# The output projection of an attention block in high and low float32r parts

## The chip, the cores and the metric

The kernel runs on one core of a Trainium2 chip. The metric is the device time of one execution in microseconds (us), lower is better. TensorE multiplies matrices, VectorE and ScalarE read its results out of PSUM, GpSimd does small element-wise work and indirect gathers, and SyncE (SP) issues most of the DMA transfers.

## What is computed

Per sequence of 125 tokens of width 192 (128 sequences), the 87 tokens with the highest scores are kept. A transformer block follows: attention with 12 heads of 64, then a shared expert and three routed ones of which two count for each token. In short:

```python
h = top_k_tokens(x, scores(x))                       # 128 x 87 x 192, float32
q, k, v = split(layernorm(h) @ w_qkv)                # 192 -> 3 x 768
o = softmax(q k^T * 64**-0.5) @ v                    # 12 heads of 64
h = h + o @ w_out + b_out                            # 768 -> 192: the output projection
h = h + shared(layernorm(h)) + top-2-of-3 experts    # silu(x g) * (x u) @ down, 192 -> 384 -> 192
```

All inputs and the output are float32.

## The kernel before

The 128 sequences are worked in 32 groups of four (GB = 4). A group has 348 kept tokens: as columns in the layout with features on the partitions (128 x 348), or as three token tiles of 116 (NT = 3, TT = 116) in the other one. Each engine has its own program, written out by hand. Engines wait for each other by counting semaphores, so the order of work on an engine is the order of its code. The first two groups and the last ones are written out, the rest is a loop of the same step.

A step of group g has three parts on TensorE (`step`, line 525):
- Seven iterations (k = 0 to 6) that mix the attention of group g with the experts of group g-1: scores of a pair of heads (`scores`, line 427), transposes of the softmax weights (`transpose_p`, line 439), gate and up products of the experts (`gate_up`), and the weighing of v (`weigh_v`, line 448), which leaves one chunk of 128 features of the attention output in PSUM bank 3. In the last iteration the expert's down products (`down`, line 488) take the place of gate and up. Group 0 has no experts to mix in.
- The transposes of the next group's normalised tokens into banks 1 and 2 (`tokens_to_features`), the other eight down products, and the output projection of group g (`project_out`, line 507).
- The projections of the next group to q, k and v (`project`), mixed with the ranking of the group after it and the transposes for this group's experts.

Matmuls in float32r take operands that were rounded to fewer bits. Where full precision is wanted, a float32 value is kept as such a high part and the rest, the low part: `w_hi`, `w_lo`, `w_rest` for weights, `h_hi`, `h_lo` for the experts' hidden values, and for the down weights `w_down`, high and low side by side in 384 columns. In `down` the high hidden part meets all 384 columns, the low one the first 256. The output projection is in plain float32: six chunks of the attention output (`oT`, which lies over the queries in `qk`) against `w_o` (128 x 6 x 192), for three token tiles, 18 matmuls of 192 columns. Two tiles go to bank 3 and one to bank 0.

The six chunks leave PSUM in turn, even ones by ScalarE, odd ones and the last by VectorE (`out_features`, lines 644 and 879; the last is line 975). `residual` (line 900) on VectorE adds the projection and the input with its bias (`hb`) to `h2`; statistics, GpSimd's power for the standard deviation, and normalising follow. At the start, SP loads the weights in pieces, ScalarE copies them to high parts, and VectorE and GpSimd subtract for the low ones; raw pieces lie in memory that later holds other tiles.

The lines that set how the chunks leave and where the projection goes:

```python
wait(pe, S["oev_a" if k % 2 else "oev_d"], g, OC // 2, (k + 1) // 2)       # weigh_v, k > 0
...
dst = ps[0:TT, 3, t * D:(t + 1) * D] if t < NT - 1 else ps[0:TT, 0, 0:D]   # project_out
last = mm(dst, oT[:, c, TT * t:TT * (t + 1)], w_o[:, c, :], start=(c == 0), stop=(c == OC - 1))
```

Of the kernel before, what the change touches and what calls it, by code (L numbers as in the profile page):

```python
# [5 lines left out]
ALU = mybir.AluOpType  # L6
# [45 lines left out]
def audio_tower_kernel(nc, x, gamma, beta, tok_w, tok_b, w_qkv, w_out, b_out, sh_gate, sh_up, sh_down,  # L52
# [49 lines left out]
    with ExitStack() as ctx:  # L102
# [11 lines left out]
        w_o = sb("w_o", [128, OC, D])  # L114
# [33 lines left out]
        xT = sb("xT", [128, 4, TOK], F32R)  # L148
        yT = sb("yT", [128, 4, TOK], F32R)
        qk = sb("qk", [128, QK, TOK])  # L150
        oT = qk[:, 0:OC, :]
# [12 lines left out]
        with nc.sbuf_tensor("raw", [128, 2 * HC * TOK], F32) as raw:  # L164
# [3 lines left out]
        th_v = sb("th", [128, 4 * I])  # L168
        th = th_v[:, 0:4 * TOK].rearrange("p (r n) -> p r n", r=4)
# [20 lines left out]
        names = """ld_const ld_bias ld_w0 ld_w1 ld_w2 ld_x st_out ld_small  # L190
# [6 lines left out]
            s_pe snmx sexp srec pnm t_pe pte pv_pe oev_a oev_d wo_pe h2s  # L197
# [28 lines left out]
        def raw_piece(k):  # L226

            return raw_qkv[:, k, :, :] if k < 2 else th_v[:, :].rearrange("p (a n) -> p a n", a=2)
# [8 lines left out]
        def raw_down(m):  # L237

            e = EP[m][0]
            src = raw[:, e * RAW + 4 * I:(e + 1) * RAW] if e < NE - 1 else th_v[:, 0:IC * D]  # L240
            return src.rearrange("p (c d) -> p c d", c=IC)

# [12 lines left out]
        def _(sp):  # L255
# [9 lines left out]
            def load_piece(k):  # L265

                w = w_qkv[:, qkv_columns(k)]
                sp.dma_start(raw_piece(k)[:, 0, :], w[0:D1, :]).then_inc(S[f"ld_w{k}"], 16)
                sp.dma_start(raw_piece(k)[0:D2, 1, :], w[D1:D, :]).then_inc(S[f"ld_w{k}"], 16)
                sp.dma_start(raw_piece(k)[D2:2 * D2, 1, :], w[D1:D, :]).then_inc(S[f"ld_w{k}"], 16)  # L270
# [56 lines left out]
            sp.dma_start(w_o[:, :, :], w_out.rearrange("(c p) d -> p c d", p=128)).then_inc(S["ld_small"], 16)  # L327
            align_v(Group(None))

# [20 lines left out]
        def _(pe):  # L350
# [97 lines left out]
            def weigh_v(g, k, ranked=False):  # L448
# [6 lines left out]
                if k > 0:  # L455

                    wait(pe, S["oev_a" if k % 2 else "oev_d"], g, OC // 2, (k + 1) // 2)
# [49 lines left out]
            def project_out(g, nxt):  # L507
                wait(pe, S["oev_a"], g, OC // 2, OC // 2)
                wait(pe, S["oev_d"], g, OC // 2, OC // 2)
                wait(pe, S["sexp"], g, HU * UNITS, HU * UNITS)  # L510
                if g.reg is None and g.off == 0:
                    pe.wait_ge(S["ld_small"], 16)
                for t in range(NT):
                    dst = ps[0:TT, 3, t * D:(t + 1) * D] if t < NT - 1 else ps[0:TT, 0, 0:D]
# [736 lines left out]
```

## Time and profile before

| | us |
|---|---|
| median of three runs | 2239.57 (2239.53 to 2240.86) |
| the profiled execution's own time | 2239.39 |
| its span in the profile | 2237.6 |
| TensorE busy | 2171.4 (97%) |
| VectorE busy | 1676.1 (75%) |
| ScalarE busy | 1321.1 (59%) |
| GpSimd busy | 781.5 (35%) |
| mean granted clock of TensorE | 0.988 |

The profile records one execution. Times of records are counted from the start of the span. A matmul record is longer than its turn on the engine, since matmuls overlap in the pipeline, so what one costs in a row of many is the distance between starts. PE is TensorE's matmul, PEld its weight load, DVE VectorE, ACT ScalarE, POOL GpSimd, SP SyncE.

### The profile page before, as it was taken

To read this page: it belongs to the slowest core of one execution; us is meant where nothing else is said; L and a number is where in the kernel's file an instruction comes from. 1 tells how busy PE (TensorE), PEld (TensorE's weight loads), DVE (VectorE), ACT (ScalarE), POOL (GpSimd) and SP (SyncE) were. 2 spreads that over 40 slices of the span, in tenths; PEclk is the share of its full clock that TensorE was granted. 3 is DMA by queue.
4 is the path that set the end of the run, shared out by engine and by line. 5 is a ranking of instruction groups with operands and counts; after the bars stand their busy time and mean duration, and the time that the engine had idled before them with its cause. 6 is when DMAs were issued, how large, how long until landed. Compare 5 with 4: busy or idle time off the path is not lost.

```text
span 2237.6 us, 59539 instructions
## 1 busy us (share of the span) xinstructions
PE 2171.4 (97%) x18560; PEld 2072.3 (93%) x18560; DVE 1676.1 (75%) x5336; ACT 1321.1 (59%) x5147; POOL 781.5 (35%) x1179
## 2 busy tenths in 40 slices
PE   3799999999999999999999999999999999999997
PEld 3699999999999999999999999999999999999997
DVE  5587777787777777777777777777777777777765
ACT  4466555666555666555666555666555676555662
POOL 3133333433333333333333333333323333323323
PEclk9699999999999999999999999999999999999998
DMA  7011111001111011110011110011110011110000
GB/s 187 11 28 37 36 36 31 14 26 36 36 36 31 10 31 36 36 35 25 16 31 36 36 35 26 14 31 36 36 33 22 20 32 36 36 32 22 16 21 10
DMA packets 60803, 72.25 MB, mean 32 GB/s; under 512 B 14820, under 2 KB 46820, under 8 KB 60760
## 3 DMA queue, kind: packets, MB, share of 16 engines
q1 hardware_dynamic: 51544, 63.02, 10.4%
q0 software_dynamic: 9216, 8.69, 1.6%
q8 instruction: 23, 0.38, 0.1%
q14 instruction: 20, 0.16, 0.0%
HBM read 28.78 MB, written 8.55 MB: 17 GB/s over the span
## 4 chain that ended last, share of the span: by engine, by line
PE 95%; issue 1%; DMA 1%; ACT 1%; DVE 1%; POOL 0%; SPq 0%; POOLq 0%; DVEq 0%; ACTq 0%
PE ps L485 27%; PE ps L503 15%; PE ps L413 14%; PE ps L516 8%; PE ps L416 8%; PE ps L436 7%; PE ps L444 7%; PE ps L461 7%; PE ps L376 2%; PE ps L358 1%; DMA h<-in_x_dram,idx 1%; DMA qk<-in_L_ffn_router_w_dram 1%; ACT p L623 1%; PE ps L368 0%; POOL h L1115 0%
## 5 line engine op out<-in xcount | busy, mean ns | idle before, releaser
L1174 POOL TENSOR_TENSOR h_lo<-th,h_hi 128x348 fp32r<-128x348 f32 x384 | 356.5, 946 | 460.9 <-ACT h_hi L642 459.9
L623 ACT ACTIVATE p<-ps,nmx 87x87 f32<-87x87 f32 x1536 | 489.4, 337 | 12.5 <-DVE nmx L853 11.2
L485 PE MATMUL ps<-yT,w_hi 128*128 128x348 f32 x1536 | 495.5, 323 | 0.0
L485 PE MATMUL ps<-yT,w_rest 128*128 128x348 f32 x1536 | 369.6, 322 | 0.0
L503 PE MATMUL ps<-w_down,h_hi 128*116 128x384 f32 x1152 | 331.3, 343 | 0.0
L623 ACT ACTIVATION_READ_ACCUMULATOR p<-ps,nmx 87x1 f32 x1536 | 322.1, 210 | 0.0
L485 PEld LDWEIGHTS ps<-yT,w_hi 128*128 128x128 f32 x1536 | 291.7, 190 | 0.0
L1115 POOL DMA_INDIRECT h<-in_x_dram,idx x96 | 126.3, 1316 | 468.4 <-issue 435.6
L485 PE MATMUL ps<-yT,w_lo 128*128 128x348 f32 x768 | 277.0, 361 | 6.3 <-DVE th L875 4.4
L485 PEld LDWEIGHTS ps<-yT,w_rest 128*128 128x128 f32 x1536 | 269.5, 188 | 0.0
L503 PE MATMUL ps<-w_down,h_lo 128*116 128x256 f32 x1152 | 260.8, 281 | 0.0
L615 ACT ACTIVATE vt<-ps 116x384 f32<-116x384 f32 x160 | 78.8, 492 | 303.1 <-PE ps L416 303.1
L611 ACT ACTIVATE qk<-ps 128x348 f32<-128x348 f32 x288 | 133.0, 462 | 200.1 <-PE ps L413 200.1
L413 PE MATMUL ps<-xT,w_hi 128*128 128x348 f32 x768 | 245.4, 321 | 0.0
L630 ACT ACTIVATE pT<-ps 87x348 f32<-87x348 f32 x384 | 176.2, 459 | 100.6 <-PE ps L444 99.2
L861 DVE TENSOR_TENSOR p<-p,rsum 87x348 f32<-87x348 f32 x384 | 202.5, 527 | 13.2
L875 DVE SCALAR_TENSOR_TENSOR th<-th,ps 128x348 f32<-128x348 f32 x384 | 198.7, 517 | 14.1 <-PE ps L485 0.9
L503 PEld LDWEIGHTS ps<-w_down,h_lo 128*116 128x116 f32 x1152 | 204.1, 178 | 0.0
L444 PE MATMUL ps<-ident,p 87*87 87x87 f32 x1536 | 198.8, 253 | 3.8 <-ACT pT L630 3.8
L869 DVE SCALAR_TENSOR_TENSOR th<-th,ps 128x348 f32<-128x348 f32 x384 | 192.8, 502 | 8.9 <-ACT th L637 8.8
L853 DVE TENSOR_REDUCE nmx<-ps 87x8 f32<-87x696 f32 x192 | 168.3, 877 | 36.6 <-PE ps L436 36.4
L516 PE MATMUL ps<-w_o,qk 128*116 128x192 f32 x1152 | 194.3, 328 | 0.0
(127 smaller groups left out, 4529.0 us busy)
## 6 DMA issues: line engine op xcount, KB each, us to landing
v<-vt SPq DMA_DIRECT2D x64, 240.0 KB
xt<-in_x_dram SPq DMA_DIRECT2D x32, 336.0 KB
v<-vt SPq DMA_DIRECT2D x64, 144.0 KB
out_dram<-acc SPq DMA_DIRECT2D x32, 252.0 KB
v<-vt SPq DMA_DIRECT2D x64, 48.0 KB
v<-vt SPq DMA_DIRECT2D x64, 39.0 KB
v<-vt SPq DMA_DIRECT2D x64, 30.0 KB
h<-in_x_dram,idx POOLq DMA_INDIRECT x96, 4.0
```

Source lines behind the costliest of these rows:

```text
L413: last = mm(dst, w[:, 128 * c:128 * (c + 1)], xT[:, xk, :], start=(k == 0), stop=(k == 4))
L416: last = mm(dst, xT[:, xk, TT * t:TT * (t + 1)], w[:, c0:c0 + VH], start=(k == 0), stop=(k == 4))
L444: last = mm(ps[0:KEEP, 2, b * KEEP:(b + 1) * KEEP], p[:, u % 2, b, :], ident[0:KEEP, 0:KEEP], start=True, stop=True, is_transpose=True)
L485: last = mm(dst, w[:, c0:c0 + 128], yT[:, xk, :], start=(k == 0), stop=(k == 4))
L503: last = mm(dst[:, 0:cols], hs[:, e * IC + c, TT * t:TT * (t + 1)], w_down[:, e, c, 0:cols], start=(k == 0), stop=(k == 5))
L516: last = mm(dst, oT[:, c, TT * t:TT * (t + 1)], w_o[:, c, :], start=(c == 0), stop=(c == OC - 1))
L623: af(p[:, u % 2, b, :], ps[0:KEEP, u % 2, b * KEEP:(b + 1) * KEEP], ACT.Exp, scale=-1.0, bias=nmx[:, u // 2 % 2, u % 2, b:b + 1], accum_ou ...
L630: af(pT[:, u % 2, :, :], bank(2, KEEP, HU * KEEP).rearrange("q (a n) -> q a n", a=HU), ACT.Copy).then_inc(S["pte"], 1)
L861: v.tensor_tensor(p[:, u % 2, :, :], p[:, u % 2, :, :], rsum[:, u % 4, :].unsqueeze(2).to_broadcast([KEEP, HU, KEEP]), ALU.mult).then_inc( ...
L869: v.scalar_tensor_tensor(out=t, in0=t, scalar=1.0, in1=bank(GU0 + 2 * (c % 2), 128, TOK), op0=ALU.add, op1=ALU.mult).then_inc(S["silus"], 1)
L875: v.scalar_tensor_tensor(out=th[:, c % 4, :], in0=th[:, c % 4, :], scalar=0.5, in1=bank(GU0 + 2 * (c % 2) + 1, 128, TOK), op0=ALU.mult, op ...
L1174: q.tensor_tensor(h_lo[:, c, :], th[:, c % 4, :], h_hi[:, c, :].bitcast(F32), ALU.subtract).then_inc(S["h_los"], 1)
```

## The change

The output projection is done in float32r with high and low parts:
- `w_o` grows to 384 columns, high and low weights side by side. The raw w_out is loaded to memory of the first routed expert's raw weights, once GpSimd has split those. ScalarE makes the high part and VectorE the low part in group 0's step (`split_out`).
- The attention output gets a high part `o_hi` (over the queries) and a low part `o_lo` (over the keys, each chunk dead once its scores are made). ScalarE copies every chunk out of PSUM as the high part, and VectorE subtracts it from what is in PSUM. The copy of chunk k - 2 stands at the head of iteration k, its subtraction behind the experts' hidden values of that iteration. Each weighing of v waits for VectorE's subtraction of the chunk before.
- `project_out` has a high matmul of 384 columns and a low one of 192 in place of each matmul of 192, and its three tiles go to banks 0, 1 and 3. It waits for the next group's features to have left bank 1.
- `residual` adds two halves for each tile, with a wait between them.
- To make room, the second part of the third raw piece of w_qkv gets a tile that lies over `yT` (`raw_k`), and `th` shrinks.

```diff
-        w_o = sb("w_o", [128, OC, D])
+        w_o = sb("w_o", [128, OC, 2 * D], F32R)
...
+        with nc.sbuf_tensor("raw_k", [128, PIECE], F32) as raw_k:
+            pass
         yT = sb("yT", [128, 4, TOK], F32R)
+        with nc.sbuf_tensor("o_parts", [128, 2, OC, TOK], F32R) as o_parts:
+            pass
         qk = sb("qk", [128, QK, TOK])
-        oT = qk[:, 0:OC, :]
+        o_hi, o_lo = o_parts[:, 0, :, :], o_parts[:, 1, :, :]
...
+        raw_out = raw[:, RAW:RAW + OC * D].rearrange("p (c d) -> p c d", c=OC)
...
-            sp.dma_start(w_o[:, :, :], w_out.rearrange("(c p) d -> p c d", p=128)).then_inc(S["ld_small"], 16)
             align_v(Group(None))
+            sp.wait_ge(S["e_los_p"], 3)
+            sp.dma_start(raw_out, w_out.rearrange("(c p) d -> p c d", p=128)).then_inc(S["ld_small"], 16)
...
-                    wait(pe, S["oev_a" if k % 2 else "oev_d"], g, OC // 2, (k + 1) // 2)
+                    wait(pe, S["oev_d"], g, OC, k)
...
             def project_out(g, nxt):
-                wait(pe, S["oev_a"], g, OC // 2, OC // 2)
-                wait(pe, S["oev_d"], g, OC // 2, OC // 2)
+                wait(pe, S["oev_a"], g, OC, OC)
+                wait(pe, S["oev_d"], g, OC, OC)
                 wait(pe, S["sexp"], g, HU * UNITS, HU * UNITS)
+                if nxt:
+                    wait(pe, S["xev_d"], g + 1, 2, 1)
                 if g.reg is None and g.off == 0:
-                    pe.wait_ge(S["ld_small"], 16)
+                    pe.wait_ge(S["wo_hi"], 1)
+                    pe.wait_ge(S["wo_lo"], 1)
                 for t in range(NT):
-                    dst = ps[0:TT, 3, t * D:(t + 1) * D] if t < NT - 1 else ps[0:TT, 0, 0:D]
+                    dst = ps[0:TT, (0, 1, 3)[t], 0:2 * D]
                     for c in range(OC):
-                        last = mm(dst, oT[:, c, TT * t:TT * (t + 1)], w_o[:, c, :], start=(c == 0), stop=(c == OC - 1))
+                        tok = slice(TT * t, TT * (t + 1))
+                        mm(dst, o_hi[:, c, tok], w_o[:, c, :], start=(c == 0), stop=False)
+                        last = mm(dst[:, 0:D], o_lo[:, c, tok], w_o[:, c, 0:D], start=False, stop=(c == OC - 1))
...
# ScalarE
-                af(oT[:, c, :], bank(3, 128, TOK), ACT.Copy).then_inc(S["oev_a"], 1)
+                af(o_hi[:, c, :], bank(3, 128, TOK), ACT.Copy).then_inc(S["oev_a"], 1)
+
+            def split_out():
+                act.wait_ge(S["ld_small"], 16)
+                af(w_o[:, :, 0:D], raw_out, ACT.Copy).then_inc(S["wo_hi"], 1)
...
+                    if attn and k >= 2:
+                        out_features(g, k - 2)
                     if attn and k >= 1:
                         copy_pT(g, 2 * k - 2)
...
-                    if attn and k in (1, 3, 5):
-                        out_features(g, k - 1)
...
+                    if attn and not ffn and k == 3:
+                        split_out()
+                if attn:
+                    out_features(g, OC - 1)
...
# VectorE
-                wait(dve, S["pv_pe"], g, PH, c + 1)
-                v.tensor_copy(oT[:, c, :], bank(3, 128, TOK)).then_inc(S["oev_d"], 1)
+                wait(dve, S["oev_a"], g, OC, c + 1)
+                v.tensor_tensor(o_lo[:, c, :], bank(3, 128, TOK), o_hi[:, c, :].bitcast(F32),
+                                ALU.subtract).then_inc(S["oev_d"], 1)
+
+            def split_out():
+                dve.wait_ge(S["wo_hi"], 1)
+                v.tensor_tensor(w_o[:, :, D:2 * D], raw_out, w_o[:, :, 0:D].bitcast(F32), ALU.subtract).then_inc(S["wo_lo"], 1)
...
                 wait(dve, S["wo_pe"], g, 2, 1)
-                v.tensor_tensor(h2[:, 0:2, :], ps[0:TT, 3, 0:2 * D].rearrange("q (t d) -> q t d", t=2), hb[:, 0:2, :],
-                                ALU.add).then_inc(S["h2s"], 1)
+                v.tensor_tensor(h2[:, 0:2, :], ps[0:TT, 0:2, 0:D], hb[:, 0:2, :], ALU.add).then_inc(S["h2m"], 1)
+                wait(dve, S["h2m"], g, 2, 1)
+                v.tensor_tensor(h2[:, 0:2, :], ps[0:TT, 0:2, D:2 * D], h2[:, 0:2, :], ALU.add).then_inc(S["h2s"], 1)
                 wait(dve, S["wo_pe"], g, 2, 2)
-                v.tensor_tensor(h2[:, 2, :], ps[0:TT, 0, 0:D], hb[:, 2, :], ALU.add).then_inc(S["h2s"], 1)
+                v.tensor_tensor(h2[:, 2, :], ps[0:TT, 3, 0:D], hb[:, 2, :], ALU.add).then_inc(S["h2m"], 1)
+                wait(dve, S["h2m"], g, 2, 2)
+                v.tensor_tensor(h2[:, 2, :], ps[0:TT, 3, D:2 * D], h2[:, 2, :], ALU.add).then_inc(S["h2s"], 1)
...
-                    if attn and k in (3, 5):
+                    if attn and k >= 2:
                         out_features(g, k - 2)
+                    if attn and not ffn and k == 4:
+                        split_out()
```

VectorE's program at the head of an iteration of the loop, before. The rows are the maximum of the scores (L853), the experts' gated and hidden values (L869, L875), the copy of a chunk of the attention output (L881), and the reciprocal for the softmax (L859); an iteration without L881 is the same but for that row.

```order
L861 TENSOR_TENSOR p<-p,rsum 87x348
L813 BN_STATS lst<-h 116x6
L43 REGISTER_ALU
L853 TENSOR_REDUCE nmx<-ps 87x8
L43 REGISTER_ALU
L869 SCALAR_TENSOR_TENSOR th<-th,ps 128x348
L875 SCALAR_TENSOR_TENSOR th<-th,ps 128x348
L881 COPY qk<-ps 128x348
L43 REGISTER_ALU
L859 RECIPROCAL rsum<-psum 87x4
```

The same place after; here this stands in every iteration from k = 2 on.

```order
L883 TENSOR_TENSOR p<-p,rsum 87x348
L835 BN_STATS lst<-h 116x6
L43 REGISTER_ALU
L875 TENSOR_REDUCE nmx<-ps 87x8
L43 REGISTER_ALU
L891 SCALAR_TENSOR_TENSOR th<-th,ps 128x348
L897 SCALAR_TENSOR_TENSOR th<-th,ps 128x348
L903 TENSOR_TENSOR o_parts<-ps,o_parts 128x348
L43 REGISTER_ALU
L881 RECIPROCAL rsum<-psum 87x4
```

The copy has become a subtraction (L903) that also reads the high part, in the same place of the row, six times a group with the last where it was three.

VectorE's program around the residual, before: combining of the experts (L897), the residual (L903, L906), the statistics (L813, L818) and the copy of a result of the next projection (L846).

```order
L897 SCALAR_TENSOR_TENSOR acc<-ps,cw,acc 116x384 x2
L43 REGISTER_ALU x2
L903 TENSOR_TENSOR h<-ps,hb 116x384
L43 REGISTER_ALU
L906 TENSOR_TENSOR h<-ps,hb 116x192
L813 BN_STATS lst<-h 116x6 x3
L43 REGISTER_ALU
L818 BN_AGGR lmv<-lst 116x2 x3
L43 ISA
L846 COPY vt<-ps 116x384
```

And after:

```order
L924 SCALAR_TENSOR_TENSOR acc<-ps,cw,acc 116x384 x2
L43 REGISTER_ALU x2
L930 TENSOR_TENSOR h<-ps,hb 116x384
L932 TENSOR_TENSOR h<-ps,h 116x384
L43 REGISTER_ALU
L934 TENSOR_TENSOR h<-ps,hb 116x192
L936 TENSOR_TENSOR h<-ps,h 116x192
L835 BN_STATS lst<-h 116x6 x3
L43 REGISTER_ALU
L840 BN_AGGR lmv<-lst 116x2 x3
L43 ISA
L868 COPY vt<-ps 116x384
```

Two more additions (L932, L936) stand between the projection and the statistics.

## Rows read from the trace of the kernel before

**Rows 1.** The page: busy time, TensorE's granted clock in 40 slices, chain by line.
```profile
PE 2171.4 (97%) x18560; PEld 2072.3 (93%) x18560; DVE 1676.1 (75%) x5336; ACT 1321.1 (59%) x5147; POOL 781.5 (35%) x1179
...
PEclk9699999999999999999999999999999999999998
...
PE ps L485 27%; PE ps L503 15%; PE ps L413 14%; PE ps L516 8%; PE ps L416 8%; PE ps L436 7%; PE ps L444 7%; PE ps L461 7%; PE ps L376 2%; PE ps L358 1%; DMA h<-in_x_dram,idx 1%; DMA qk<-in_L_ffn_router_w_dram 1%; ACT p L623 1%; PE ps L368 0%; POOL h L1115 0%
```

**Rows 2.** Timeline of TensorE, a steady group: start us, us, line, operation, count [idle].
```profile
1036.12 0.41 PE L503 MATMUL ps<-w_down,h_hi 128*116 128x384 f32 x1
1036.37 0.40 PE L503 MATMUL ps<-w_down,h_lo 128*116 128x256 f32 x2
...
1043.23 6.01 PE L516 MATMUL ps<-w_o,qk 128*116 128x192 f32 x36
1048.94 0.47 PE L416 MATMUL ps<-w_lo,xT 128*116 128x384 f32 x1
...
1049.96 0.34 PE L416 MATMUL ps<-w_lo,xT 128*116 128x384 f32 x1
...
1051.71 0.34 PE L416 MATMUL ps<-w_lo,xT 128*116 128x384 f32 x1
```

**Rows 3.** Timeline of TensorE, 348 columns in the gate and up products.
```profile
999.95 0.32 PE L485 MATMUL ps<-yT,w_lo 128*128 128x348 f32 x1
...
1001.57 0.32 PE L485 MATMUL ps<-yT,w_lo 128*128 128x348 f32 x1
```

**Rows 4.** Timeline of TensorE, two runs of transposes; groups by form, their means.
```profile
1010.88 0.47 PE L444 MATMUL ps<-ident,p 87*87 87x87 f32 x4
...
1035.54 0.81 PE L376 MATMUL ps<-ident,xn 116*128 116x116 f32 x6
...
L444 PE MATMUL ps<-ident,p 87*87 87x87 f32 x1536 | 198.8, 253 | 3.8 <-ACT pT L630 3.8
...
L376 PE MATMUL ps<-ident,xn 116*128 116x116 f32 x384 | 52.2, 274 | 20.2 <-ACT xn L595 20.2
```

**Rows 5.** Timelines of TensorE and VectorE, the projection of group 0.
```profile
99.25 7.86 PE L516 MATMUL ps<-w_o,qk 128*116 128x192 f32 x36
106.82 0.47 PE L416 MATMUL ps<-w_lo,xT 128*116 128x384 f32 x1
...
99.41 1.10 DVE L837 TENSOR_TENSOR xT<-ps,xT 128x348 fp32r<-128x348 f32 x2 [0.74 <-ACT xT L605]
```

**Rows 6.** Timelines of VectorE, ScalarE and TensorE, iterations of a steady group.
```profile
1011.29 0.18 DVE L859 RECIPROCAL rsum<-psum 87x4 f32<-87x4 f32 x1 [0.45 <-ACT p L623]
...
1036.59 0.95 DVE L837 TENSOR_TENSOR xT<-ps,xT 128x348 fp32r<-128x348 f32 x2 [0.41 <-ACT xT L605]
...
1015.03 0.46 ACT L630 ACTIVATE pT<-ps 87x348 f32<-87x348 f32 x1 [0.72 <-PE ps L444]
...
1012.92 0.83 PE L461 MATMUL ps<-pT,v 87*64 87x87 f32 x16
```

**Rows 7.** Groups by form, ScalarE and VectorE: busy, mean ns | idle before.
```profile
L647 ACT ACTIVATE qk<-ps 128x348 f32<-128x348 f32 x96 | 44.3, 461 | 22.7 <-PE ps L461 22.7
...
L881 DVE COPY qk<-ps 128x348 f32<-128x348 f32 x96 | 49.5, 516 | 8.5 <-PE ps L461 5.0
```

**Rows 8.** Timelines of GpSimd and VectorE, behind the residual of a steady group.
```profile
1051.37 0.86 POOL L1107 TENSOR_TENSOR lrs<-lrs,neg_half 116x3 f32<-116x3 f32 x1
...
1052.78 0.56 DVE L846 COPY vt<-ps 116x384 f32<-116x384 f32 x1 [1.76 <-PE ps L416]
```

**Rows 9.** The chain that ended last, behind the last group's projection.
```profile
2192.04 0.37 DVE h L906
```

**Rows 10.** DMA issues (us to landing), and ScalarE and VectorE, start of the program.
```profile
w_o<-in_L_attn_w_out_dram SPq DMA_DIRECT2D x1, 576.0 KB, 7.8
...
90.28 0.46 ACT L630 ACTIVATE pT<-ps 87x348 f32<-87x348 f32 x1 [2.49 <-PE ps L444]
...
92.02 0.17 DVE L859 RECIPROCAL rsum<-psum 87x4 f32<-87x4 f32 x1 [1.24 <-ACT p L623]
```

More of the change, by code:

```diff
@@ L167, in audio_tower_kernel @@
         h_lo = sb("h_lo", [128, HC, TOK], F32R)
-        th_v = sb("th", [128, 4 * I])
-        th = th_v[:, 0:4 * TOK].rearrange("p (r n) -> p r n", r=4)
+        th_v = sb("th", [128, 4 * TOK])
+        th = th_v[:, :].rearrange("p (r n) -> p r n", r=4)
         raw_qkv = qk[:, :, :].rearrange("p c n -> p (c n)")[:, 0:4 * PIECE].rearrange("p (r a n) -> p r a n", r=2, a=2)
@@ L186, in audio_tower_kernel @@
         GU0 = 4
-        names = """ld_const ld_bias ld_w0 ld_w1 ld_w2 ld_x st_out ld_small
+        names = """ld_const ld_bias ld_w0 ld_w1 ld_w2 ld_x st_out ld_small wo_hi wo_lo
             c_ident c_mask c_neg c_gw c_bw c_s0 c_rw w_his w_los e_his e_los_d e_los_p e_rows ld_e0 ld_e1 ld_e2 ld_e3
@@ L196, in audio_tower_kernel @@
             xt_pe xev_a xev_d prj prj_a prj_d
-            s_pe snmx sexp srec pnm t_pe pte pv_pe oev_a oev_d wo_pe h2s
+            s_pe snmx sexp srec pnm t_pe pte pv_pe oev_a oev_d wo_pe h2m h2s
             yt_pe yev_a yev_d gate_pe up_pe tanhs silus hts h_his h_los dn_pe comb total
@@ L224, in audio_tower_kernel, with raw_piece @@
         CS = NE * NT
-        def raw_piece(k):
-            return raw_qkv[:, k, :, :] if k < 2 else th_v[:, :].rearrange("p (a n) -> p a n", a=2)
+        def raw_piece(k, part):
+            if k < 2:
+                return raw_qkv[:, k, part, :]
+            return th_v[:, 0:PIECE] if part == 0 else raw_k[:, :]
         RAW = 4 * I + IC * D
@@ L267, in load_piece @@
                 w = w_qkv[:, qkv_columns(k)]
-                sp.dma_start(raw_piece(k)[:, 0, :], w[0:D1, :]).then_inc(S[f"ld_w{k}"], 16)
-                sp.dma_start(raw_piece(k)[0:D2, 1, :], w[D1:D, :]).then_inc(S[f"ld_w{k}"], 16)
-                sp.dma_start(raw_piece(k)[D2:2 * D2, 1, :], w[D1:D, :]).then_inc(S[f"ld_w{k}"], 16)
+                sp.dma_start(raw_piece(k, 0), w[0:D1, :]).then_inc(S[f"ld_w{k}"], 16)
+                sp.dma_start(raw_piece(k, 1)[0:D2, :], w[D1:D, :]).then_inc(S[f"ld_w{k}"], 16)
+                sp.dma_start(raw_piece(k, 1)[D2:2 * D2, :], w[D1:D, :]).then_inc(S[f"ld_w{k}"], 16)
             def load_expert(e):
@@ L578, in split_weights @@
                 act.wait_ge(S[f"ld_w{k}"], 16 * 3)
-                af(w_hi[:, qkv_columns(k)], raw_piece(k)[:, 0, :], ACT.Copy)
-                af(w_rest[:, qkv_columns(k)], raw_piece(k)[:, 1, :], ACT.Copy).then_inc(S["w_his"], 1)
+                af(w_hi[:, qkv_columns(k)], raw_piece(k, 0), ACT.Copy)
+                af(w_rest[:, qkv_columns(k)], raw_piece(k, 1), ACT.Copy).then_inc(S["w_his"], 1)
             def split_experts(m):
@@ L727, in split_low @@
                 cols = qkv_columns(k)
-                v.tensor_tensor(w_lo[:, cols], raw_piece(k)[:, 0, :], w_hi[:, cols].bitcast(F32), ALU.subtract)
-                v.tensor_tensor(w_rest[D2:2 * D2, cols], raw_piece(k)[D2:2 * D2, 1, :],
+                v.tensor_tensor(w_lo[:, cols], raw_piece(k, 0), w_hi[:, cols].bitcast(F32), ALU.subtract)
+                v.tensor_tensor(w_rest[D2:2 * D2, cols], raw_piece(k, 1)[D2:2 * D2, :],
                                 w_rest[D2:2 * D2, cols].bitcast(F32), ALU.subtract).then_inc(S["w_los"], 1)
```

## The prediction

> **What bounds the kernel now.** I read the page first, then the chain, then TensorE's own timeline. TensorE is busy for 2171.4 of 2237.6 us, the granted clock is at nine tenths or full in every slice but the second and the last, and the lines that lead the chain that ended last are TensorE's [rows 1]. In a steady group nothing else ends a wait: from 1036.12 us on, matmul follows matmul into the next projections [rows 2]. So a microsecond of TensorE work saved or added in each of the 32 groups counts 32 times, and work of VectorE and ScalarE counts only where TensorE comes to wait for it. The output projection is 8% of the chain [rows 1].
>
> **TensorE, the term that decides.** Before, one group's projection is 18 float32 matmuls of 192 columns; the profile has each twice, so 36 records, and from its start to that of the next matmul it takes 1048.94 - 1043.23 = 5.71 us [rows 2], 317 ns for a matmul. After, each is replaced by two float32r matmuls: the high part of the attention output against 384 columns (high and low weights side by side), and its low part against the 192 high columns.
> - 384 columns: between two starts of the w_lo rows in the next projection there are 10 matmuls of 384 columns, in 1051.71 - 1049.96 = 1.75 us [rows 2]: 175 ns each.
> - 192 columns in float32r: no such matmul is in the trace. The nearest is the low part of the expert's down projection, same stationary shape (128x116), 256 columns. From 1036.12 to 1043.23, 24 pairs of one 384 and one 256 run in 7.11 us [rows 2], 296 ns a pair, so 296 - 175 = 121 ns for 256 columns. Ten of 348 columns take 1001.57 - 999.95 = 1.62 us [rows 3], 162 ns each. From 256 to 384 columns the price grows by 54 ns for 128 columns, 0.42 ns a column; that gives 121 - 64 x 0.42 = 94 ns for 192.
> - A floor from the stationary side: the transposes of 87 stationary columns follow each other every (470 - 253) / 3 = 72 ns, those of 128 every (810 - 274) / 5 = 107 ns [rows 4], 0.83 ns a stationary column both times (their moving sides, 87 and 116, don't fit one price as well). For 116 that is 97 ns. It is hidden behind 160 ns of a 384 but not behind a 192. I take 97 ns for the low matmul, the larger of the two readings.
>
> The Trainium skill (TensorE: Matmul & The Clock Gate, section on LDWEIGHTS) has the weight load at its number of columns over 1.2 ns, 97 ns for 116; the transposes agree with 72 and 107 ns. The same page's back-to-back gap of N/2.4 + 2.5 ns would make the low matmul 82.5 ns and the sum 18 x 32 x 14.5 ns = 8 us lower, an estimate by that page; the 384-column rows, at 175 ns where it says 162.5, do not bear it out.
>
> A pair costs 175 + 97 = 272 ns, a group 18 x 272 = 4.90 us, and **0.81 us are saved in a group**. For 31 groups: 25.1 us. In group 0 the projection takes 106.82 - 99.25 = 7.57 us [rows 5], as the clock is still low for part of it; scaled by 4.90/5.71 it saves 1.1 us.
>
> Bounds of the low matmul: below, the columns alone, 192 x 0.42 = 80 ns (pair 255 ns, 4.59 us, saves 1.12 a group); above, if a narrow one is no cheaper than 256 columns, 121 ns (pair 296 ns, 5.33 us, saves 0.38). I take 97 because both nearest readings lie there. Steeper prices are rivals below.
>
> **New wait before the projection.** It now also waits for the first VectorE subtraction of the next group's features, as its second bank is the one they are read from. In a steady group that subtraction runs at 1036.59, 6 us ahead of the projection's start at 1043.23 [rows 2, 6]: nothing. In group 0 no expert work lies between: the subtraction starts at 99.41 and takes half of 1.10 us, so the projection starts at 100.0 where it started at 99.25 [rows 5]: **+0.75 us, once**. Queued behind it on TensorE are the next projections. The last group has no such wait.
>
> **Six copies and six subtractions for six copies.** ScalarE copies all six chunks now (3 more, 461 ns each), VectorE subtracts in all six (516 ns, as its copy of the same shape) [rows 7]. A weighing of chunk k waits for VectorE's subtraction of chunk k-1, which waits for ScalarE's copy. What hides them, in an iteration of 5.59 us:
> - ScalarE: the added copy stands ahead of the pT copy, for which ScalarE idles 0.72 us at 1015.03 [rows 6]; it fits in from 1014.31 on. In the other iterations the copy was there already and only moves behind the high-hidden copies, with the same work ahead of the pT copy.
> - VectorE: at 1011.29 it has sat idle 0.45 us until the exponentials were done [rows 6]; the subtraction, about 0.44 to 0.53 us of its queue, fills that. It ends near 1011.3, and the weighing that waits for it starts at 1012.92 [rows 6]: 1.6 us to spare. The reciprocal behind it is late by under 0.1 us, and the transposes that wait for its product begin only in the next iteration, over 2 us later. If that cover were gone, each of the two iterations with a new subtraction would lose up to 0.44 us.
> - The last chunk: copied at about 1035.6 to 1036.0, subtracted to 1036.6; the projection waits for it until 1043.23. Nothing.
>
> **Residual.** VectorE adds the high product and then the low one: 2 ops become 4, with a wait for itself between each two. The first two token tiles (0.56 us an add) are done while TensorE is at the third, 6 x 272 ns = 1.63 us. Behind the end of the projection there is one more add of 192 columns: +0.36 and 0.04 for the wait, 0.4 us. In a steady group the statistics go to GpSimd, which ends its power at 1052.2, and normalising comes only behind the copy at 1052.78 that TensorE sets [rows 8]: 0.5 us of cover, so nothing. In the last group that chain is the chain of the end [rows 9]: **+0.4 us**. The next projections use other banks, and the rank rows that wait for the residual come 5 us later.
>
> **Start.** The load of w_out moves behind the aligning of v and a wait for GpSimd's third weight split, that is to about 52 us, and behind it on SP's queue stands the load of x for group 2, used only near 100 us. It took 7.8 us to land [rows 10], so it is there by 60, and its split comes after iteration 3, at about 88. ScalarE's half, 1152 columns, is under 3.3 x 461 ns = 1.5 us [rows 7], inside its wait of 2.49 us at 90.28. VectorE's is under 3.3 x 516 ns = 1.7 us and comes behind 0.5 us of subtraction from 90.27 on, and the next reciprocal was at 92.02 [rows 7, 10]: at most +0.45 us, and as a part of each 516 ns is paid once an instruction, I take **+0.2 us**.
>
> **Sum.** -25.1 - 1.1 + 0.75 + 0.4 + 0.2 = -24.85 us. The profiled execution took 2239.39 us (span 2237.6 and 1.8 around it), the median is 2239.57, 0.2 above, which changes nothing: 2239.4 - 24.85 = **2214.5 us**. With the bounds: 80 ns gives -34.7 - 1.5 + 1.35 = -34.9, 2204.5; 121 ns gives -11.8 - 0.5 + 1.35 = -11, 2228.4.
>
> **Rivals.**
> - A, slower: **a narrow float32r matmul runs at the float32 price.** No float32r matmul under 256 columns is in the trace, and the down projection moves 256 columns for its low part where 192 are its own, a sign that narrow ones may be dear. The place is the low matmul; the price would be the 317 ns of the same 192 columns in float32 [rows 2]. A pair is then 492 ns, a group 8.86 us, +3.15; 31 groups make +97.6, group 0 (7.57 x 8.86/5.71) +4.2, and with the 1.35 above +103: 2342 us. It decides from 317 - 175 = 142 ns for a low matmul on. Against it: float32 has two records for each matmul and float32r one, at every width seen, and the price is straight from 384 to 256.
> - B, slower: half of that, one record of the float32 kind, 159 ns. A pair 334 ns, +0.30 a group, with the rest +11: 2250 us.
> - C, about the same: the cover on VectorE fails. Two subtractions in iterations 2 and 4, 0.44 us each, reach TensorE through the softmax chain: 0.88 x 31 = 27 us, all of the gain, 2241 us; half of it is likelier, 2228. Against it are the idle stretches above, although the one on VectorE is filled to the last 0.1 us.
>
> **How the numbers follow.** Forecast with its bounds 0.77, A 0.12, B 0.05, C 0.06. A measurement of this kernel can tell about 0.2% (4.5 us) from no change. Faster: 0.77 and half of C, 0.80; same: the other half, 0.03; slower: A and B, 0.17. The range runs from the lower bound, 2204, through the upper one, 2228, to a part of C, 2233; A and B are left out.
>
> **What would show it.** In the profile after: the projection's 36 matmuls in 4.9 us (4.6 to 5.3), with a pair every 272 ns; at 334 ns it is B, at 492 ns A. The period of a group 66.3 us where it was 67.1. No idle time of TensorE ahead of the weighing beyond what was there; if VectorE releases it, C. One gap of 0.75 us before the first projection. The forecast is wrong if the low matmul costs over 142 ns, or if the group gives back outside the projection what it saves there.

## The result, and the profile after

| | before | after |
|---|---|---|
| median, us | 2240.22 (2239.53 to 2241.18) | 2217.54 (2215.95 to 2219.53) |
| ratio, 95% interval | | 0.9899 (0.9885 to 0.9912) |
| span of the profiled execution | 2237.6 | 2215.4 |
| VectorE busy | 1676.1 | 1754.6 |

The change makes the kernel 1.0% faster. 2214.5 us was predicted, with a range of 2204 to 2233; the time is 3.0 us above the forecast.

The page of the changed kernel: busy time, granted clock in 40 slices, chain by line. They answer to [rows 1].

```profile
PE 2146.9 (97%) x18560; PEld 2046.7 (92%) x18560; DVE 1754.6 (79%) x5497; ACT 1345.3 (61%) x5244; POOL 786.6 (36%) x1179
...
PEclk9599999999999999999999999999999999999998
...
PE ps L494 28%; PE ps L512 15%; PE ps L422 14%; PE ps L425 8%; PE ps L445 7%; PE ps L470 7%; PE ps L453 7%; PE ps L529 5%; PE ps L530 2%; PE ps L385 2%; PE ps L367 1%; DMA qk<-in_L_ffn_router_w_dram 1%; DMA h<-in_x_dram,idx 1%; ACT p L637 0%; PE ps L377 0%
```

TensorE still sets the time. The output projection was 8% of the chain (L516) and is now 7% (L529 and L530); VectorE, busy 78.5 us more, is not in the chain's leading lines.

TensorE's timeline in a steady group after: start us, us, line, operation. It answers to [rows 2].

```profile
1034.50 0.34 PE L529 MATMUL ps<-w_o,o_parts 128*116 128x384 f32 x1
1034.67 0.25 PE L530 MATMUL ps<-w_o,o_parts 128*116 128x192 f32 x1
1034.76 0.35 PE L529 MATMUL ps<-w_o,o_parts 128*116 128x384 f32 x1
...
1039.19 0.36 PE L529 MATMUL ps<-w_o,o_parts 128*116 128x384 f32 x1
1039.38 0.25 PE L530 MATMUL ps<-w_o,o_parts 128*116 128x192 f32 x1
1039.47 0.35 PE L425 MATMUL ps<-w_lo,xT 128*116 128x384 f32 x1
1039.66 0.34 PE L425 MATMUL ps<-w_hi,xT 128*116 128x384 f32 x1
...
1100.76 0.34 PE L529 MATMUL ps<-w_o,o_parts 128*116 128x384 f32 x1
```

The same timeline of the kernel before, the second matmul behind the projection, and the start of the next group's projection (the last row was read up to a point inside the projection, so its count of 4 is not that of the whole).

```profile
1049.26 0.34 PE L416 MATMUL ps<-w_hi,xT 128*116 128x384 f32 x1
...
1110.36 0.81 PE L516 MATMUL ps<-w_o,qk 128*116 128x192 f32 x4
```

- The projection takes 1039.47 - 1034.50 = 4.97 us where it took 5.71: 276 ns a pair.
- The first matmul behind it hands over after 1039.66 - 1039.47 = 0.19 us where it was 1049.26 - 1048.94 = 0.32: another 0.13 us.
- Together 0.87 us, which is what the period of this group shows: 1100.76 - 1034.50 = 66.26 us, before 1110.36 - 1043.23 = 67.13. The median of all periods, from the start of one group's projection to that of the next, is 66.27 us after and 67.13 before: 0.86 us. The periods of the experiments below are such medians.

Where the 22.3 us of the two spans (2237.64 and 2215.36) come from, by the starts of the projections:

| stretch | before | after | difference |
|---|---|---|---|
| to the start of group 0's projection | 99.25 | 101.75 | +2.50 |
| from there to group 1's | 68.99 | 67.73 | -1.26 |
| from group 1's to group 31's | 2017.75 | 1994.61 | -23.14 |
| behind the start of group 31's | 51.65 | 51.26 | -0.39 |

Thirty periods of -0.86 would be -25.8 and the third row has only -23.1, since two groups stall and do so for 2.8 us longer than before (below).

**The start.** Timelines of group 0 in the changed kernel, TensorE, its weight loads, and VectorE, answering to [rows 5].

```profile
99.50 1.42 PE L385 MATMUL ps<-ident,xn 116*128 116x116 f32 x6
101.75 0.64 PE L529 MATMUL ps<-w_o,o_parts 128*116 128x384 f32 x1 [0.83 <-DVE xT L859]
...
101.72 0.27 PEld L529 LDWEIGHTS ps<-w_o,o_parts 128*116 128x116 f32 x1 [1.17 <-issue]
...
100.87 1.10 DVE L859 TENSOR_TENSOR xT<-ps,xT 128x348 fp32r<-128x348 f32 x2 [0.24 <-ACT xT L619]
```

The new wait is there and VectorE's subtraction ends it. From the start of the transposes to that of the projection it is 2.25 us; before it was 99.25 - 98.03 = 1.22. So the wait costs 1.03 us. The subtraction begins 1.37 us behind the transposes as before (99.41 - 98.03), but between its end (100.87 and half of 1.10 is 101.4) and the first weight load there are another 0.3 us. The rest of the +2.50, 1.47 us, is there before the transposes start. Most of it is older still: the first transposes of the program, in the kernel before and in the changed one.

```profile
32.69 1.42 PE L376 MATMUL ps<-ident,xn 116*128 116x116 f32 x6 [15.69 <-ACT xn L595]
```

```profile
33.66 1.42 PE L385 MATMUL ps<-ident,xn 116*128 116x116 f32 x6 [16.46 <-ACT xn L609]
```

Of the change, only the early load of w_out, which is no longer there, could act by then, and that takes work away. In eleven profiles of the changed kernel and its variants this start lies between 32.51 and 33.78 us: it scatters from execution to execution by more than the 0.97 us between these two. The other 0.5 us lies between the first transposes and those of group 0, a distance that scatters as well: 64.9 to 66.5 us in the same eleven profiles, 65.3 in the kernel before.

**What hides the added work.** VectorE and ScalarE in an iteration that had no copy before, and VectorE and GpSimd behind the residual, answering to [rows 6, 8].

```profile
1007.61 0.51 DVE L903 TENSOR_TENSOR o_parts<-ps,o_parts 128x348 fp32r<-128x348 f32 x1
1008.14 0.18 DVE L881 RECIPROCAL rsum<-psum 87x4 f32<-87x4 f32 x1
...
1006.30 0.46 ACT L644 ACTIVATE pT<-ps 87x348 f32<-87x348 f32 x1 [0.38 <-PE ps L453]
...
1042.16 0.86 POOL L1139 TENSOR_TENSOR lrs<-lrs,neg_half 116x3 f32<-116x3 f32 x1
...
1043.20 0.56 DVE L868 COPY vt<-ps 116x384 f32<-116x384 f32 x1 [1.39 <-PE ps L425]
```

The subtraction L903 fills what was VectorE's idle time ahead of the reciprocal, which now follows with none. ScalarE still idles, 0.38 us. GpSimd's power ends at 1043.02 and the copy that TensorE sets comes at 1043.20, so 0.18 us of cover is left. In the last group the residual's two additions, 0.39 us apart, stand in the chain of the end, answering to [rows 9]:

```profile
2169.27 0.37 DVE h L934
2169.66 0.37 DVE h L936
```

**The two stalled groups.** In the 11th and the 22nd group (groups 10 and 21) TensorE waits for something else. GpSimd, VectorE and TensorE in the changed kernel, and a window of it (from:to, us; busy time and instructions of PE, PEld, DVE, ACT, POOL; granted clock; DMA).

```profile
728.12 1.28 POOL L1147 DMA_INDIRECT h<-in_x_dram,idx  x1 [3.43 <-issue]
...
733.64 0.36 DVE L835 BATCH_NORM_STATS2 lst<-h 116x6 f32<-116x192 f32 x1 [2.27 <-DMA h<-in_x_dram,idx]
...
735.80 0.43 PE L494 MATMUL ps<-yT,w_lo 128*128 128x348 f32 x1 [1.82 <-DVE th L897]
...
736.81 0.49 PE L494 MATMUL ps<-yT,w_hi 128*128 128x348 f32 x1
737.11 0.49 PE L494 MATMUL ps<-yT,w_lo 128*128 128x348 f32 x1
...
735.00:740.00 5.00, 4.20 (x28) 3.72 (x30) 3.76 (x10) 4.22 (x22) 2.76 (x10) 0.66 0.00 0
```

The same in the kernel before.

```profile
734.87 1.28 POOL L1115 DMA_INDIRECT h<-in_x_dram,idx  x1 [3.68 <-issue]
...
742.61 0.42 PE L485 MATMUL ps<-yT,w_lo 128*128 128x348 f32 x1 [2.12 <-DVE th L875]
...
743.51 0.32 PE L485 MATMUL ps<-yT,w_lo 128*128 128x348 f32 x1
743.67 0.32 PE L485 MATMUL ps<-yT,w_hi 128*128 128x348 f32 x1
...
742.00:746.50 4.50, 3.89 (x47) 3.48 (x48) 3.55 (x10) 4.03 (x20) 2.32 (x9) 1.00 0.00 0
```

The chain that ended last runs through the pause and the transfer in the kernel before (start us, us, what):

```profile
731.19 3.68 issue
...
736.45 3.97 DMA h<-in_x_dram,idx
```

GpSimd issues three indirect gathers for the group after. In these two groups 3.4 to 3.8 us pass between the first and the second, 0.3 us in the others. VectorE waits for the gathered rows ahead of its statistics, behind that wait stand the maximum of the scores and the experts' hidden values, and TensorE waits for those. The idle time is no longer than before (1.82 and 2.31 us, before 2.12 and 2.25). But after it TensorE ran at the lower of its two levels, 1.2 GHz, for some microseconds: 0.66 is the mean of the window, and matmuls of 348 columns start 0.30 us apart (736.81 and 737.11) where the kernel before has 0.16 (743.51 and 743.67). So the stalled groups take 3.6 and 4.0 us more than a steady one, before 2.3 and 2.5: 2.8 us of the gain are given back.

### The profile page after: what moved, and what is told of

Read it like the earlier page. It is cut to its first block, busy times and chain, and to the rows that moved or that the text cites. A ratio compares the mean times of both kernels' runs of the same rounds, so it can differ in the third digit from the quotient of the medians.

```text
span 2215.4 us, 59856 instructions
## 1 busy us (share of the span) xinstructions
PE 2146.9 (97%) x18560; PEld 2046.7 (92%) x18560; DVE 1754.6 (79%) x5497; ACT 1345.3 (61%) x5244; POOL 786.6 (36%) x1179
## 4 chain that ended last, share of the span: by engine, by line
PE 95%; issue 1%; DMA 1%; ACT 1%; DVE 1%; POOL 1%; SPq 0%; POOLq 0%; DVEq 0%; ACTq 0%
PE ps L494 28%; PE ps L512 15%; PE ps L422 14%; PE ps L425 8%; PE ps L445 7%; PE ps L470 7%; PE ps L453 7%; PE ps L529 5%; PE ps L530 2%; PE ps L385 2%; PE ps L367 1%; DMA qk<-in_L_ffn_router_w_dram 1%; DMA h<-in_x_dram,idx 1%; ACT p L637 0%; PE ps L377 0%
## 5 line engine op out<-in xcount | busy, mean ns | idle before, releaser
L897 DVE SCALAR_TENSOR_TENSOR th<-th,ps 128x348 f32<-128x348 f32 x384 | 198.9, 518 | 14.2 <-PE ps L494 1.0
L875 DVE TENSOR_REDUCE nmx<-ps 87x8 f32<-87x696 f32 x192 | 168.4, 877 | 40.2 <-PE ps L445 40.2
L512 PEld LDWEIGHTS ps<-w_down,h_hi 128*116 128x116 f32 x1152 | 188.2, 178 | 0.1
```

What stands on the lines that cost most here:

```text
L512: last = mm(dst[:, 0:cols], hs[:, e * IC + c, TT * t:TT * (t + 1)], w_down[:, e, c, 0:cols], start=(k == 0), stop=(k == 5))
L875: v.tensor_reduce(nmx[:, k % 2, :, :], ps[0:KEEP, 0:2, 0:HU * KEEP].rearrange("q o (a m) -> q o a m", a=HU), AX_X, ALU.min).then_inc(S["sn ...
L897: v.scalar_tensor_tensor(out=th[:, c % 4, :], in0=th[:, c % 4, :], scalar=0.5, in1=bank(GU0 + 2 * (c % 2) + 1, 128, TOK), op0=ALU.mult, op ...
```

## The experiments

The first question was the size of the low matmul: is it set by its columns or by a floor? The second was whether the work added on VectorE is hidden, and by how much. The third was what the new wait and the stalls cost.

**Low matmul over 256 columns** (low256).

```diff
-                        last = mm(dst[:, 0:D], o_lo[:, c, tok], w_o[:, c, 0:D], start=False, stop=(c == OC - 1))
+                        last = mm(dst[:, 0:256], o_lo[:, c, tok], w_o[:, c, 0:256], start=False, stop=(c == OC - 1))
```

> The low matmul moves 256 columns where it moved 192. If narrow float32r matmuls are priced by their columns or by the weight load (the forecast), a pair goes from 277 to about 296 ns: 19 ns x 576 = 11 us more than the changed kernel, about 2229 us. If a narrow one were dearer than 256 columns, this would be faster than the changed kernel instead.

Measured: 2226.28 us, ratio 0.994 (0.9923 to 0.9956). The period is 66.56 us, 0.29 longer. A group's projection takes 5.28 us for 4.97, 17 ns more a matmul, and its pair is 276 + 17 = 293 ns, where 24 pairs of the down projection gave 296 [rows 2]. So 256 columns cost more than 192, but by less than the 27 ns that the price for a column would give.

**Low matmul over 128 columns** (low128).

```diff
-                        last = mm(dst[:, 0:D], o_lo[:, c, tok], w_o[:, c, 0:D], start=False, stop=(c == OC - 1))
+                        last = mm(dst[:, 0:128], o_lo[:, c, tok], w_o[:, c, 0:128], start=False, stop=(c == OC - 1))
```

> The low matmul moves 128 columns only; the low parts of 64 output columns are left out. Theory 1, columns alone: 0.42 ns x 64 = 27 ns less for each low matmul, 27 x 576 = 15.5 us less than the changed kernel, 2202 us. Theory 2, the load of the 116 stationary columns is a floor of about 90 to 97 ns that 192 columns already touch: no change, 2217 us within 2.

Measured: 2215.18 us, ratio 0.9887 (0.9871 to 0.9904), period 66.25 us. Its timeline on TensorE:

```profile
1033.47 0.34 PE L529 MATMUL ps<-w_o,o_parts 128*116 128x384 f32 x1
1033.64 0.22 PE L530 MATMUL ps<-w_o,o_parts 128*116 128x128 f32 x1
1033.70 0.38 PE L529 MATMUL ps<-w_o,o_parts 128*116 128x384 f32 x1
1033.92 0.22 PE L530 MATMUL ps<-w_o,o_parts 128*116 128x128 f32 x1
```

A third fewer columns bring almost nothing: a group's projection takes 4.94 us, 0.04 less, a pair 274 ns. The low matmul makes way sooner (0.06 us to the next high one, 0.09 at 192 columns), but the high one then holds longer (1033.92 - 1033.70 = 0.22, not 1039.38 - 1039.19 = 0.19), and the sum is nearly the same. By the price for a column it would have been 18 x 64 x 0.42 ns = 0.48 us a group. The low matmul sits on a floor that its moving columns do not set.

**Three matmuls of 192 in place of one of 384 and one of 192** (three192).

```diff
-                        mm(dst, o_hi[:, c, tok], w_o[:, c, :], start=(c == 0), stop=False)
+                        mm(dst, o_hi[:, c, tok], w_o[:, c, 0:D], start=(c == 0), stop=False)
+                        mm(dst, o_hi[:, c, tok], w_o[:, c, D:2 * D], start=False, stop=False)
```

and each residual takes one addition, as all three sum up in the same 192 columns.

> The same three products, high x high, high x low, low x high, as three float32r matmuls of 192 columns into the same 192 columns of PSUM, and one add for the residual instead of two. Nothing wide lies between to hide a weight load. Columns alone: 3 x 89 = 267 ns where a pair takes 277, 6 us less, 2211 us. A floor of 97 ns for each: 291 ns, 14 x 576 = 8 us more, 2225 us. The end chain is 0.4 us shorter in both.

Measured: 2229.62 us, ratio 0.9956 (0.994 to 0.9973), period 66.75 us. Its timeline:

```profile
1044.93 0.27 PE L529 MATMUL ps<-w_o,o_parts 128*116 128x192 f32 x1
1045.04 0.26 PE L530 MATMUL ps<-w_o,o_parts 128*116 128x192 f32 x1
1045.13 0.27 PE L531 MATMUL ps<-w_o,o_parts 128*116 128x192 f32 x1
1045.24 0.26 PE L529 MATMUL ps<-w_o,o_parts 128*116 128x192 f32 x1
```

Three take 1045.24 - 1044.93 = 0.31 us. Over a group it is 5.48 us for 54 matmuls, 102 ns each with no wide matmul between. The projection grows by 0.50 us and the period by 0.48, where 18 x (3 x 102 - 276) ns = 0.54 us would be expected of that. This is the floor seen by itself: 102 ns at 192 columns, and by the pairs of low128 (274 - 175 = 99 ns) about the same at 128. All of these have 116 stationary columns, loaded anew for each matmul. The Trainium skill (TensorE: Matmul & The Clock Gate, section on LDWEIGHTS) has 116/1.2 = 97 ns for the load of 116 columns; the 102 ns of three192 lie 5% above it.

That the floor is this load is argued, not shown, as no run varies the stationary columns, and the transposes of [rows 4] do not show it either. These are their rows read closer, in the kernel before:

```profile
1035.69 0.46 PE L376 MATMUL ps<-ident,xn 116*128 116x116 f32 x3
...
1036.09 0.26 PE L376 MATMUL ps<-ident,xn 116*128 116x116 f32 x1
...
1011.11 0.24 PE L444 MATMUL ps<-ident,p 87*87 87x87 f32 x1
```

With 87 stationary columns the four start every (1011.11 - 1010.88)/3 = 77 ns, not 72. With 128 the second to the sixth start every (1036.09 - 1035.69)/4 = 100 ns; the first takes about 150. So a stationary column would cost 0.88 ns in one and 0.78 in the other, while the moving columns, 87 and 116, fit one price at least as well: 0.88 and 0.86 ns, near the 317/2 = 159 ns for 192 columns of a float32 record, 0.83 ns.

**Almost no subtraction** (nosub). VectorE subtracts one column, and the low matmul reads the high part, so that the low part of the attention output is left out.

```diff
-                        last = mm(dst[:, 0:D], o_lo[:, c, tok], w_o[:, c, 0:D], start=False, stop=(c == OC - 1))
+                        last = mm(dst[:, 0:D], o_hi[:, c, tok], w_o[:, c, 0:D], start=False, stop=(c == OC - 1))
...
-                v.tensor_tensor(o_lo[:, c, :], bank(3, 128, TOK), o_hi[:, c, :].bitcast(F32),
+                v.tensor_tensor(o_lo[:, c, 0:1], bank(3, 128, 1), o_hi[:, c, 0:1].bitcast(F32),
```

> VectorE subtracts one column of each chunk only, and the low matmul reads the high part instead, so the low part of the attention output is left out; TensorE does the same work. The subtractions were forecast as hidden in full: the same time as the changed kernel, 2217.5 within 2 us, apart from up to 1 us at the start. If VectorE's work reaches TensorE (rival C), this is faster by 5 to 27 us.

Measured: 2215.98 us, ratio 0.9894 (0.9877 to 0.991), period 66.27 us. The subtractions cost nothing in a steady group: all of their time is covered. ScalarE's copies are still in this run.

**The subtraction twice** (dblsub), the second behind a wait for the first, in all six iterations.

```diff
+                                ALU.subtract).then_inc(S["osub"], 1)
+                wait(dve, S["osub"], g, OC, c + 1)
+                v.tensor_tensor(o_lo[:, c, :], bank(3, 128, TOK), o_hi[:, c, :].bitcast(F32),
                                 ALU.subtract).then_inc(S["oev_d"], 1)
```

> Each subtraction on VectorE is done twice, with a wait between: about 0.5 us more on VectorE in each of six iterations. If the slack read from the trace before holds (1.6 us to the weighing that waits, over 2 us to the transposes), a group's period stays at 66.3 us and the time within 3 us of 2217.5. If the cover is used up, a period grows by 0.5 to 3 us, 2233 to 2310 us.

Measured: 2233.04 us, ratio 0.9956 (0.9939 to 0.9973), period 66.87 us, 0.60 longer. VectorE and TensorE in the one iteration that became longer (6.20 us for 5.59), and a row of TensorE's waits (us in total, times, longest):

```profile
1029.02 0.52 DVE L897 SCALAR_TENSOR_TENSOR th<-th,ps 128x348 f32<-128x348 f32 x1
...
1029.59 0.43 PE L494 MATMUL ps<-yT,w_lo 128*128 128x348 f32 x1 [0.38 <-DVE th L897]
...
PE ps L494 <- DVE th L897: 15.6, 32, 2.3
```

So the cover is real but thin: one more subtraction of 0.52 us in each iteration, and it is gone in one of the six, the one in which VectorE also normalises two token tiles. And it fails in another place than I had thought. What comes to wait in every group is neither the weighing nor the transposes, but the gate and up products, for the hidden values (L897) that leave their banks.

**The new wait only ahead of the third tile** (latewait). The tiles go to banks 0, 3 and 1, and each residual addition takes one tile.

```diff
-                if nxt:
-                    wait(pe, S["xev_d"], g + 1, 2, 1)
...
-                    dst = ps[0:TT, (0, 1, 3)[t], 0:2 * D]
+                    if nxt and t == NT - 1:
+                        wait(pe, S["xev_d"], g + 1, 2, 1)
+                    dst = ps[0:TT, (0, 3, 1)[t], 0:2 * D]
```

> The tiles of the projection go to banks 0, 3 and 1, so that only the third waits for the next group's features to leave bank 1; the residual adds each tile by itself. In group 0 the projection of the changed kernel starts 1.0 us late for that wait (TensorE idle 0.83 us); this takes it away: 1 us less, 2216.5 us, and no idle time of TensorE before the projection. Rival: VectorE's two more adds lengthen something, 2218 us or more.

Measured: 2214.32 us, ratio 0.9873 (0.9857 to 0.989). Its TensorE in group 0:

```profile
99.63 1.42 PE L385 MATMUL ps<-ident,xn 116*128 116x116 f32 x6
100.86 0.64 PE L529 MATMUL ps<-w_o,o_parts 128*116 128x384 f32 x1
```

The gap is 1.23 us and has no idle time in it, as in the kernel before (1.22), and the steady period stays at 66.27: the wait cost 1.0 us, once. In the whole time one microsecond can't be told from the scatter; the interval overlaps that of the changed kernel.

**The statistics one iteration later** (latestats). VectorE waits for the gathered rows in iteration 2, not 1, and takes the statistics of the three tiles in iterations 2, 3 and 3.

```diff
-                    if nxt and k == 1:
+                    if nxt and k == 2:
                         wait(dve, S["ld_h"], g + 1, 16 * NT, 16 * NT)
-                    if nxt and k in (1, 2, 3):
-                        ln_tile_stats(h, "x", k - 1)
+                    if nxt and k in (2, 3):
+                        ln_tile_stats(h, "x", k - 2)
+                    if nxt and k == 3:
+                        ln_tile_stats(h, "x", 2)
```

> VectorE's wait for the gathered rows of the next group, and its first statistics, move from iteration 1 to iteration 2 (statistics in iterations 2, 3 and 3). In the profile of the changed kernel two groups of 32 take 3.5 and 4.0 us longer than the rest: the gather lands late, VectorE waits 2.4 us for it, TensorE stands idle 1.8 to 2.3 us, and its granted clock is low for a while after. Theory: with the wait one iteration later (5.6 us) the stall is gone: 7.5 us less, 2210 us. Rival: it only moves, or the two more rows in iteration 3 hold up TensorE: no gain.

Measured: 2211.88 us, ratio 0.9864 (0.9847 to 0.988). No group stalls any more. But the steady period is 66.36 us: the iteration with two statistics has become longer by 0.09 us, 2.8 us in all.

**Both** (both): latewait and latestats together.

> The late wait for bank 1 and the late statistics together: 8.5 us less than the changed kernel if both act, 2209 us.

Measured: 2209.85 us, ratio 0.9857 (0.984 to 0.9873), period 66.36 us.

**The kernel before with the late statistics** (before_latestats): the edit of latestats in the kernel before.

> The kernel before with the late statistics alone. Its two stalled groups take 2.4 us more than the rest each. If the stall is the whole of it: 4.8 us less, 2235.4 us. Against the changed kernel with the same edit (2211.9) the difference is then the change without the stalls: 23.5 us; if the stalls cost the changed kernel more than the one before (its granted clock falls behind them), this difference is larger than the 22.7 us between the two without the edit.

Measured: 2236.11 us in 10 runs, beside 2238.46 us in 13 runs of the kernel before, ratio 0.9989 (0.9979 to 0.9998). The stalls are gone there too. By the medians that is 2.35 us: 4.8 us of stalls less 2.3 for a period of 67.20 us, 0.07 longer (0.3 in group 1), would leave 2.5. It is smaller than the 0.2% that single comparisons tell, but with these many runs the interval just leaves out 1. By their profiles the stalls cost 4.8 us in the kernel before and 7.6 in the changed one. The medians point the same way: with the late statistics in both, the two are 2236.11 - 2211.88 = 24.2 us apart, without them 22.7; but these runs are of different chips.

**The statistics in iterations 2, 2 and 3** (both2), with latewait. It is to keep the late wait and spare the overfull iteration 3.

```diff
-                    if nxt and k in (2, 3):
-                        ln_tile_stats(h, "x", k - 2)
-                    if nxt and k == 3:
-                        ln_tile_stats(h, "x", 2)
+                    if nxt and k in (2, 3):
+                        ln_tile_stats(h, "x", 2 * (k - 2))
+                    if nxt and k == 2:
+                        ln_tile_stats(h, "x", 1)
```

> As the run with both edits, but the statistics in iterations 2, 2 and 3 instead of 2, 3 and 3. In that run one iteration of each group is 0.09 us longer than in the changed kernel, the one in which VectorE has two rows of statistics beside the subtraction. If iteration 2 has room, the period is back at 66.26 us: 0.09 x 30 = 2.7 us less, 2207 us; if not, 2210 us.

Measured: 2205.87 us, ratio 0.9852 (0.9835 to 0.9868), period 66.27 us. GpSimd's pause is still there, and TensorE no longer notices it:

```profile
726.12 1.28 POOL L1151 DMA_INDIRECT h<-in_x_dram,idx  x1 [3.40 <-issue]
...
731.81 0.41 PE L494 MATMUL ps<-yT,w_lo 128*128 128x348 f32 x1
...
728.00:733.00 5.00, 5.00 (x58) 4.81 (x58) 4.55 (x11) 4.61 (x20) 4.78 (x8) 1.00 0.15 36
```

Full clock, TensorE busy through the whole window, and the fastest kernel of this study.

**The changed kernel once more** (after_again), on the same chip as both2.

> The changed kernel as it is, on the same chip as the two others. 2217.5 us within 2. Its profile tells whether the start (TensorE's first transposes at 33.66 us, 0.97 us later than before) and the two long groups (3.5 and 4.0 us over the rest) are the same in another execution: if the late start is scatter of the weight loads, it differs by more than 0.5 us.

Measured: 2216.87 us, ratio 0.9899 (0.9882 to 0.9915). That interval and the one of both2 do not overlap: both2 is faster by 11.0 us. In its profile the stalled groups took 5.3 and 3.8 us more than a steady one, and the clock fell as well, here after the first:

```profile
736.19 0.43 PE L494 MATMUL ps<-yT,w_lo 128*128 128x348 f32 x1 [2.04 <-DVE th L897]
...
736.00:741.00 5.00, 4.81 (x43) 4.08 (x43) 3.17 (x9) 4.05 (x18) 2.91 (x7) 0.67 0.00 0
```

The spans of the two profiles, 2217.0 and 2204.9 us, are 12.1 us apart. 9.1 us of stalls and about 1 of the wait make up some 10 of them; the rest lies at the start and the end.

## Why the prediction was right, and where it missed

- **What bounds.** Right for a steady group: TensorE's saving arrives in the period one for one.
- **The low matmul.** Right in kind, and a little low in size: 97 ns taken, about 101 by the pair (276 - 175) and 102 in three192. A pair is 276 ns, not 272, and a group's projection 4.97 us, not 4.90. That a floor sets it and not its moving columns is shown by low128: the reading of 94 ns from the columns was near by chance, and the lower bound of 80 ns was not reached even at 128 columns. But the 97 ns came from a misread row, and that they are near is luck. The term took the floor from the transposes at 72 and 107 ns, by subtracting the mean length of such a record over the whole trace, where their starts are 77 and 100 ns apart; 0.83 ns a stationary column "both times" isn't there, and neither is the agreement with 72 and 107 ns. That the load of the stationary side is the floor stays open.
- **Not in the sum:** the first matmul of the next projections starts its successor 0.13 us sooner. With it and the dearer pair a group saves 0.86 us, not 0.81, 1.5 us over 30 periods.
- **The new wait.** Place, releaser and "once" right, mis-sized: 1.03 us for 0.75. The term let the projection start at the end of VectorE's first subtraction; the traces have another 0.3 us from that end to TensorE's weight load.
- **Subtractions and copies.** Hidden, as said: the subtractions by nosub, the copies by the period, whose 0.86 us is all of TensorE's own saving. The rival that this cover fails had the wrong place: it named the softmax chain, and dblsub shows that TensorE first waits for the hidden values ahead of the gate and up products, with one more subtraction in each iteration and in one iteration of the six.
- **The residual.** 0.39 us in the last group for a predicted 0.4; hidden elsewhere, with 0.18 us to spare where 0.5 less 0.4 was to be left.
- **The start.** The +0.2 us for splitting w_out can't be read: the start of the profile differs by more than 1 us from run to run before that split begins.
- **What failed: "In a steady group nothing else ends a wait."** Not every group between the first and the last is a steady one. Two of them stall behind GpSimd's gathers, and [rows 1] has that transfer in the chain with 1%, which I didn't follow to its places. The forecast carried these stalls over as they were, and in this profile they cost 2.8 us more. It is the largest term of the miss, and the granted clock after them is what differs.
- **The rivals** of a dear narrow matmul (159 or 317 ns) are out: with one record a matmul, 192 and 128 columns cost the same floor.

The profiled execution lost 22.3 us (2239.39 to 2217.13) for a predicted 24.85. The differences: stalls +2.8, start +1.3 (1.5 less the 0.2 foreseen), wait +0.3, against steady groups -1.5 (30 x 0.05) and group 0 -0.2 (1.27 for 1.1); together +2.7, for 2.6 us. So the nearness of the median, 3.0 us off, is partly luck: terms of both signs, and a start of the profile that scatters by as much as one of them.

**What stays open.** Why the clock falls behind the stalls. The extra time of the first and second stalled group was 2.3/2.5 us in the profile before. In those of the changed kernel and its variants it was 3.6/4.0, 5.3/3.8 (after_again), 2.4/3.8 (low256), 2.4/4.2 (low128), 2.4/2.3 (three192), 2.2/3.8 (nosub), 4.0/2.3 (latewait) and 3.9/3.8 (dblsub). In every one of these 18 groups the clock fell where the extra time was 3.6 us or more, and did not where it was 2.5 or less; the idle time ahead, 1.8 to 2.4 us, does not part the two. That the falls are more frequent in the changed kernel is more than the luck of two profiles: the mean granted clock was 0.984 to 0.986 in each of its 8 executions on record, and 0.987 or 0.988 in each of the 12 of latestats, both and both2, where nothing stalls. Of 27 executions of the kernel before that ran beside the experiments 18 had 0.988, the clock of its profile without a fall; nine were lower, down to 0.985. What in the change makes a fall likelier isn't shown. Nor is it shown why GpSimd pauses in just these groups.

## What to carry to other kernels

Splitting a float32 matmul into float32r parts pays as long as the sum of its parts is counted with a floor for each: here, with 116 stationary columns loaded for every matmul, a part cost about 100 ns at 192 columns as at 128. So put both weight halves side by side in one wide matmul, and don't expect trimming the narrow one to pay. Take a floor from starts in a row, not from the length of a merged row less a mean. Where an in-order engine waits for a transfer that is usually early, look for the few groups in which it is late, and put the wait one step later: here that was worth 8 to 9 us (latewait to both2 8.4 by the medians, 9.1 by the stalls of after_again), more than any side term of the forecast, and the statistics had to be spread so that no iteration of VectorE became overfull. A new wait costs the handover between the engines too, and a cover is as wide as the fullest iteration leaves it, not as the mean does.

## What the hardware showed that was not expected

- GpSimd pauses between the first and second of three indirect gathers by 3.2 to 3.9 us in two of 32 groups, the same two in all 13 profiles, and by 0.3 us in every other group.
- After a gap of about 2 us TensorE's granted clock fell to the lower level in some executions (mean 0.66 behind 1.82 us and 0.67 behind 2.04, each over 5 us) and stayed full in others with as long a gap (1.00 behind 2.12 us).
- Float32r matmuls of 192 and of 128 columns cost nearly the same: periods 66.27 and 66.25 us, pairs of 276 and 274 ns.
- The start of the first transposes scatters by 1.3 us between executions, which in a difference of two profiles is more than most terms of such a sum.
